# Quarter-array products in the second expert layer of a four-stage audio tower, a reordered sign copy, and new step tables

## The chip, the cores and the metric

The kernel runs on the 8 cores of one Trainium2 chip. Each core works through 4 of the 32 sequences and none talks to another. The metric is the device time in microseconds of the slowest core.

## The reference, cut to what matters

Each sequence of 512 rows and 128 channels passes through five layers:

```python
h = conv(sign(x), sign(kernel), 3 taps) -> batch norm              # 510 rows, 64 channels
h = h + softmax(ln(h) Q K^T ln(h)^T / sqrt(64)) ln(h) VO           # 8 heads of rank 32
h = h + top-1 mixture of 8 experts on gelu(ln(h) W1 + b1)          # 256 hidden
h = h + (relu(causal logits) / row count) v Wo                     # one head
h = h + routed experts(ln(h))                                      # top 2 of 6
```

The last layer is the one whose products change. With `f` the normalised rows:

```python
h1 = relu(einsum('bsd,edh->bseh', f, expert_w1) + expert_b1)       # 6 experts, 64 -> 64
h2 = relu(einsum('bseh,ehf->bsef', h1, expert_w2) + expert_b2)     # 64 -> 64, each expert its own
out = einsum('bsef,efo->bseo', h2, expert_w3) + expert_b3
```

## The kernel before, in words

Every engine runs a list of steps written out by hand, one table per engine (`PE_STEPS` for TensorE, `DVE_STEPS`, `ACT_STEPS`, `POOL_STEPS`, `SP_STEPS`). An entry such as `e2@2.1` is step `e2` of sequence 2, part 1. Within an engine the order of the table is the order of execution; between engines semaphores hold a step until what it reads is there and what it overwrites has been read. `warm@0.18` issues 18 products of an identity with itself into a scratch bank; nobody reads them (line 1329).

The steps of a sequence, in order of data: `signs` (VectorE for sequence 0, GpSimd later) takes the signs of x; `xq` turns them on TensorE (line 1383) and ScalarE copies them out of PSUM (line 789); `conv` and batch norm give `h0`; `moments1`, `centre1`, `parts1` are the first layer norm on VectorE with an inverse root on GpSimd (`root1`); `xt1` turns the rows, `z` projects a pair of heads, split by ScalarE and GpSimd into high and low f16 parts. For each of 4 head pairs and 4 row blocks, `max` computes scores for maxima (line 1307 into `m_bank`) that VectorE reduces (line 1101); `shift` turns the maxima and a DMA on SP lays them into `z_all`; `scores` (line 1460, two row halves of the array into two banks) and `exp` on ScalarE give probabilities; `ctx` (line 1476, two column halves of the array into one bank, fp32) gives contexts. `sums` and `vo` end attention, with GpSimd or VectorE adding up heads. `xt2`, `hid`, `gate`, `y` are the mixture, `xt3`, `zl`, `vl`, `lg`, `av` the causal attention, `xt4`, `rh`, `rl`, `e1`, `e2`, `o` the routed experts. Steps of different sequences are interleaved; the tail after the last attention step holds parts of `vo` to `o` of all sequences.

The six experts are held as three pairs. A pair's second-layer weights are a 128x128 block diagonal matrix (`e2_w`), its third-layer weights too (`e3_w`), both from the `wide` load. `second_layer` (`e2`) is one full-array fp32 product of a pair, 128 rows by 512 columns. The trace shows each such fp32 product as two records. ScalarE adds the bias and takes the relu (line 909), and `third_layer` (`o`) reads all three pairs.

Most TensorE steps write to one of three `g_bank`s in rotation: a step waits until the output of the step three places earlier in `BANK_STEPS` has been read (`bank_free`). At the start, weights are scaled by their peaks: `fold_heads`, `heads_peak`, `turn_head_peaks`, `heads_tops`, `spread_heads`, `heads_split` for the head projections, and `fold_model`, `weight_peaks` (lines 991 to 996), `turn_weight_peaks`, `weight_tops`, `spread_weights`, `weight_scales` for the others. SP issues all input loads in the first 7.5 us.

## Time and profile before

| | before |
|---|---|
| median of 3 runs | 294.06 us (291.78 to 295.91) |
| the profiled execution, slowest core | 296.56 us |
| its span | 294.8 us |
| spans of the cores | 288.9 to 294.8 us |
| TensorE busy | 278.4 us (94%), 2005 products |
| VectorE, ScalarE, GpSimd busy | 75%, 56%, 47% |
| products of `warm` steps | 300, 24.3 us |
| `e2` products | 24 records, 12 steps |

A busy TensorE is not TensorE at its peak: products are pipelined and their ends are modelled, so the time from one product's start to the next one's is what it takes. Two products on different parts of the array can run at the same time. The granted clock is a share of TensorE's full 2.4 GHz; 0.50 is 1.2 GHz.

### The profile page before, as it was taken

The page shows a single profiled execution, that of the slowest core. Times are in us where ns is not written, and L with a number is a line of the kernel's source. Part 1 is how long each engine was busy: PE and PEld are TensorE (multiplying, and loading weights), DVE is VectorE, ACT ScalarE, POOL GpSimd, SP SyncE. Part 2 cuts the span into 40 slices and gives each one's busy share as a digit, 9 for nine tenths or more (in the row PEclk, how much of TensorE's full clock was granted, in tenths as well). Part 3 has the DMA queues.
Part 4 walks back from the last instruction along what each step waited for, and adds up shares of the span by engine and source line. Part 5 has one row for each costly group of instructions (what it writes and reads, how often), then busy time and mean ns, then how long its engine had stood idle before and what let it go on. Part 6 is the DMA issues. An engine that isn't in the chain of part 4 may idle for free.

```text
span 294.8 us, 5720 instructions; the slowest of 8 cores (288.9 to 294.8 us)
## 1 busy us (share of the span) xinstructions
PE 278.4 (94%) x2005; PEld 138.9 (47%) x2005; DVE 220.4 (75%) x567; ACT 164.6 (56%) x279; POOL 139.3 (47%) x269
## 2 busy tenths in 40 slices
...
DMA packets 4276, 4.04 MB, mean 14 GB/s; under 512 B 3128, under 2 KB 3448, under 8 KB 4120
## 3 DMA queue, kind: packets, MB, share of 16 engines
...
q10 hardware_dynamic: 128, 0.20, 0.3%
q14 instruction: 12, 0.10, 0.1%
HBM read 3.05 MB, written 0.52 MB: 12 GB/s over the span
## 4 chain that ended last, share of the span: by engine, by line
PE 69%; DVE 20%; POOL 3%; issue 3%; DMA 2%; ACT 1%; ACTq 0%; POOLq 0%; DVEq 0%
PE g_bank L1307 27%; PE c_bank L1476 18%; PE s_bank L1460 12%; PE m_bank L1307 6%; DVE neg_max L1101 5%; DMA attn_in<-attn_pack 2%; DVE ln_stats L1040 2%; PE s_bank L1329 1%; DVE ln_moments L1043 1%; PE s_bank L1307 1%; DVE o_tmp L1268 1%; POOL vo_tmp L726 1%; DVE att_t L1203 1%; DVE ln_d L1051 1%; PE g_bank L1394 1%
## 5 line engine op out<-in xcount | busy, mean ns | idle before, releaser
L837 ACT ACTIVATE probs<-s_bank,exp_scale 128x512 f32<-128x512 f32 x128 | 81.7, 683 | 52.5 <-PE s_bank L1460 52.0
L1101 DVE TENSOR_REDUCE neg_max<-m_bank 128x2 f32<-128x1020 f32 x64 | 78.0, 1218 | 27.3 <-PE m_bank L1307 26.9
L1476 PE MATMUL c_bank<-probs,xn 128*64 128x512 f32 (+1 forms) x256 | 66.9, 619 | 0.0
L1460 PE MATMUL s_bank<-z_all,xt 64*128 64x512 f16 x384 | 52.8, 381 | 0.3
L720 POOL TENSOR_TENSOR z_all<-z_whole,z_all 128x512 f16<-128x512 f32 x16 | 18.4, 1156 | 41.5 <-ACT z_whole L812 39.9
L704 POOL TENSOR_TENSOR ln_r<-ln_var,minus_half 128x4 f32<-128x4 f32 x16 | 17.4, 1087 | 37.5 <-DVE ln_var L1045 37.5
L1460 PEld LDWEIGHTS s_bank<-z_all,xt 64*128 64x128 f16 x384 | 15.8, 95 | 31.0 <-ACT probs L837 10.5
L1307 PE MATMUL m_bank<-xt,z_all 64*128 64x510 f16 x128 | 25.0, 386 | 2.8 <-DVE neg_max L1101 2.5
L1329 PE MATMUL s_bank<-idb 128*128 128x128 bf16 x300 | 24.3, 245 | 1.6 <-POOL idb L619 1.6
L1476 PEld LDWEIGHTS c_bank<-probs,xn 128*64 128x64 f32 (+1 forms) x256 | 14.0, 136 | 24.6 <-issue 20.6
L1329 PEld LDWEIGHTS s_bank<-idb 128*128 128x128 bf16 x300 | 22.1, 112 | 5.0 <-issue 1.9
L779 ACT ACTIVATE xt<-g_bank 128x512 f16<-128x512 f16 (+1 forms) x16 | 11.3, 703 | 20.5 <-PE g_bank L1399 15.7
L1307 PEld LDWEIGHTS m_bank<-xt,z_all 64*128 64x128 f16 x128 | 6.2, 93 | 30.0 <-DVE neg_max L1101 18.5
L726 POOL TENSOR_TENSOR y_tmp<-y_tmp 128x256 f32<-128x256 f32 x14 | 10.3, 735 | 20.4 <-DVE y_tmp L1182 20.3
L1307 PE MATMUL g_bank<-vo_blocks,context 128*128 128x128 f32 x128 | 16.8, 280 | 0.0
L1307 PEld LDWEIGHTS g_bank<-vo_blocks,context 128*128 128x128 f32 x128 | 15.6, 192 | 2.2 <-issue 1.7
L729 POOL TENSOR_TENSOR o_tmp<-o_tmp 128x192 f32<-128x192 f32 x14 | 8.9, 639 | 15.2 <-DVE o_tmp L1268 15.2
L909 ACT ACTIVATE e_t<-g_bank,wide 128x512 f32<-128x512 f32 x12 | 8.2, 686 | 12.0 <-PE g_bank L1307 11.8
L1307 PE MATMUL g_bank<-mix_hi,hid_lo 128*128 128x8 f16 (+1 forms) x64 | 14.9, 273 | 0.0
L1307 PE MATMUL g_bank<-mix_lo,hid_hi 128*128 128x8 f16 (+1 forms) x64 | 14.9, 273 | 0.0
L1307 PE MATMUL g_bank<-mix_hi,hid_hi 128*128 128x8 f16 (+1 forms) x64 | 14.9, 272 | 0.0
L1182 DVE TENSOR_TENSOR y_tmp<-g_bank,gate 128x512 f32<-128x512 f32 x16 | 10.9, 689 | 4.0 <-PE g_bank L1307 2.5
...
## 6 DMA issues: line engine op xcount, KB each, us to landing
...
z_all<-shift_rows SPq DMA_DIRECT2D x16, 2.0 KB
sum_rows<-context SPq DMA_DIRECT2D x16, 4.0 KB
...
```

Source lines behind the costliest of these rows:

```text
L704: g.tensor_tensor(ln[which - 1]["r"][:], ln[which - 1]["var"][:], minus_half[:], ALU.pow).then_inc(factor_ready[which].sem, 1)
L720: g.tensor_tensor(z_all[:, k, 1, :], z_whole[k % 2][:], z_all[:, k, 0, :], ALU.subtract).then_inc(heads_lo_in.sem, 1)
L726: chain.link(pool, g.tensor_tensor(t[:, 0:4], t[:, 0:4], t[:, 4:8], ALU.add))
L729: chain.link(pool, g.tensor_tensor(t[:, 0:3], t[:, 0:3], t[:, 3:6], ALU.add))
L779: a.activation(dst(b), bank(what, b)[:].bitcast(dt)[:, 0:width], ACT.Copy).then_inc(signal_.sem, 1)
L837: a.activation(probs[m % PROBS][:], s_bank[m % 2][:], ACT.Exp, scale=exp_scale[:, h:h + 1]).then_inc(probs_ready.sem, 1)
L1101: v.tensor_reduce(neg_max[:].rearrange("p (q s t) -> p q s t", q=PAIRS, s=2)[:, p, :, t], m_pair[:, :, 0:T], axis=AX, op=ALU.max, negate=T ...
L1182: v.tensor_tensor(y_tmp[k % 2][:], bank("y", b, k)[:].rearrange("p (e d) -> p e d", e=E0), over(gate[:, k, :, None], [P, E0, D]), ALU.mult ...
L1307: last = t_.matmul(dst, lhs, rhs, start=start and n == 0, stop=n == len(pairs) - 1, skip_group_check=True)
L1329: t_.matmul(s_bank[1][:, 0:P], idb[:], idb[:], start=True, stop=True, skip_group_check=True)
L1460: last = t_.matmul(s_bank[s][:], xt1[b % 2][half(s), x_part, columns(j)], z_all[half(s), p, z_part, :], start=n == 0, stop=n == 2, skip_gr ...
L1476: last = t_.matmul(c_bank[s * D:(s + 1) * D, :], xn1[b % 2][0:keys, j, :], probs[(2 * q + s) % PROBS][0:keys, :], start=j == 0, stop=j == ...
```

## The change

Four things change.

1. `second_layer` computes each pair as two products of 64 rows by 64 columns of the array, one for each expert of the pair, without the zero blocks. For pairs 0 and 2, expert 0's output goes to partitions 0 to 63 and expert 1's to 64 to 127, as before. For pair 1 (`CROSSED`) they are swapped.
2. Since pair 1 comes out swapped, its bias and third-layer weights are loaded once more with their halves swapped, by four small DMAs behind the loads of x, and `layer2` and `third_layer` read those. Both wait for the four DMAs at sequence 0.
3. The copy of x's signs from PSUM writes its output in order of address and reads with a stride; before it read in order and wrote with a stride.
4. All five step tables are replaced. The steps are the same; their order and the `warm` counts change, from 300 products to 291. In the tail, the order of the expert steps changes in a few places: `e2@0.2` before `e1@1.0`, `xt3@2` before `y@3.1`, `av@3` behind `e1@2.2`. At the start, `fold_heads@0.0` comes before `xq@0`, VectorE's `signs@0` fourth instead of second, `moments1@1` before `heads_split@0.1` and `max@0.0`, `weight_peaks@0` behind `max@0.6`, and `turn_weight_peaks@0` behind `scores@0.3`.

The start and the tail of the tables, before and after, and the code:

```diff
 PE_STEPS
-warm@0.56 xq@0 fold_heads@0.0 spread_bn@0 conv@0 fold_heads@0.1 xq@1 warm@0.22 conv@1 turn_head_peaks@0 warm@0.15
-xt1@0 spread_heads@0 warm@0.10 z@0.0 warm@0.10 max@0.0 turn_wo@0 z@0.1 warm@0.8 max@0.1 z@0.2 warm@0.18 max@0.2
-warm@0.19 max@0.3 fold_model@0 warm@0.11 max@0.4 shift@0.0 warm@0.18 max@0.5 z@0.3 scores@0.0 turn_weight_peaks@0
-max@0.6 scores@0.1 ctx@0.0 max@0.7 scores@0.2 ctx@0.1 max@0.8 shift@0.1 xq@2 scores@0.3 max@0.9 ctx@0.2 scores@0.4
+warm@0.52 fold_heads@0.0 warm@0.4 xq@0 spread_bn@0 conv@0 xq@1 fold_heads@0.1 conv@1 warm@0.10 turn_head_peaks@0
+warm@0.23 spread_heads@0 xt1@0 warm@0.17 z@0.0 turn_wo@0 warm@0.3 max@0.0 warm@0.37 max@0.1 warm@0.19 max@0.2 z@0.1
+warm@0.4 max@0.3 z@0.2 warm@0.4 max@0.4 warm@0.3 shift@0.0 fold_model@0 z@0.3 xq@2 max@0.5 warm@0.6 scores@0.0
+max@0.6 scores@0.1 max@0.7 ctx@0.0 scores@0.2 ctx@0.1 max@0.8 shift@0.1 scores@0.3 turn_weight_peaks@0 ctx@0.2
...
-sums@3 vo@3.0 vo@3.1 y@2.3 vo@3.2 e2@0.0 e1@0.1 vo@3.3 e2@0.1 e1@0.2 xt4@1 warm@0.18 rh@1 e1@1.0 e2@0.2 rl@1 o@0.0
-xt2@3 o@0.1 hid@3 o@0.2 warm@0.16 o@0.3 e2@1.0 warm@0.17 gate@3 e1@1.1 y@3.0 y@3.1 y@3.2 y@3.3 xt3@2 e2@1.1 zl@2
-vl@2 e1@1.2 warm@0.8 lg@2.0 e2@1.2 lg@2.1 lg@2.2 lg@2.3 o@1.0 av@2 xt3@3 o@1.1 o@1.2 zl@3 warm@0.3 vl@3 warm@0.14
-lg@3.0 lg@3.1 warm@0.3 xt4@2 lg@3.2 lg@3.3 rh@2 e1@2.0 o@1.3 rl@2 e1@2.1 av@3 e1@2.2 e2@2.0 e2@2.1 e2@2.2 warm@0.13
-o@2.0 warm@0.8 xt4@3 o@2.1 rh@3 o@2.2 e1@3.0 o@2.3 rl@3 e1@3.1 e2@3.0 e1@3.2 e2@3.1 e2@3.2 warm@0.13 o@3.0 o@3.1
-o@3.2 o@3.3
+e2@0.0 e1@0.1 vo@3.3 e2@0.1 e1@0.2 xt4@1 warm@0.10 rh@1 e2@0.2 e1@1.0
+rl@1 o@0.0 xt2@3 o@0.1 hid@3 o@0.2 warm@0.16 o@0.3 e2@1.0 warm@0.15 gate@3 e1@1.1 y@3.0 xt3@2 y@3.1 y@3.2 y@3.3
+e2@1.1 zl@2 vl@2 e1@1.2 warm@0.8 lg@2.0 e2@1.2 lg@2.1 lg@2.2 lg@2.3 o@1.0 av@2 xt3@3 o@1.1 o@1.2 zl@3 warm@0.11 vl@3
+warm@0.4 lg@3.0 lg@3.1 warm@0.3 xt4@2 lg@3.2 lg@3.3 rh@2 o@1.3 e1@2.0 rl@2 e1@2.1 e1@2.2 av@3 e2@2.0 e2@2.1 e2@2.2
+warm@0.16 o@2.0 warm@0.17 xt4@3 o@2.1 rh@3 o@2.2 e1@3.0 o@2.3 rl@3 e1@3.1 e2@3.0 e1@3.2 e2@3.1 e2@3.2 warm@0.9 o@3.0
+o@3.1 o@3.2 o@3.3
 DVE_STEPS
-heads_first@0.0 signs@0 heads_first@0.1 kernel_signs@0 conv@0 moments1@0 centre1@0 heads_peak@0 parts1@0
-heads_tops@0 conv@1 heads_split@0.0 heads_split@0.1 max@0.0 moments1@1 max@0.1 max@0.2 wo_turned@0 max@0.3 shift@0.0
-max@0.4 weight_peaks@0 max@0.5 centre1@1 max@0.6 parts1@1 max@0.7 shift@0.1 max@0.8 weight_tops@0 max@0.9 max@0.10
+heads_first@0.0 heads_first@0.1 kernel_signs@0 signs@0 conv@0 moments1@0 centre1@0 heads_peak@0 parts1@0
+heads_tops@0 conv@1 heads_split@0.0 moments1@1 heads_split@0.1 max@0.0 max@0.1 max@0.2 max@0.3 wo_turned@0 shift@0.0
+max@0.4 max@0.5 centre1@1 max@0.6 weight_peaks@0 max@0.7 shift@0.1 max@0.8 parts1@1 max@0.9 weight_tops@0 max@0.10
...
+        e3_crossed = sb("e3_crossed", [P, P])
+        eb2_crossed = sb("eb2_crossed", [P, 1])
...
                 for b in range(2, B):
                     load_x(b)
+                for half in range(2):
+                    here, there = slice(half * D, (half + 1) * D), slice((1 - half) * D, (2 - half) * D)
+                    e3_lo, eb2_lo = PACK["e3"][0] + CROSSED * P, PACK["eb2"][0] + CROSSED
+                    sp.dma_start(e3_crossed[here, :], wide_pack[there, e3_lo:e3_lo + P]).then_inc(crossed_in, 16)
+                    sp.dma_start(eb2_crossed[here, :], wide_pack[there, eb2_lo:eb2_lo + 1]).then_inc(crossed_in, 16)
...
-                a.activation(xq_t[:, 0:T_IN].rearrange("c (q n) -> c n q", n=NB),
-                             bank("xq", b)[:].bitcast(BF16)[:, 0:T_IN].rearrange("c (n q) -> c n q", n=NB),
+                a.activation(xq_t[:, 0:T_IN].rearrange("c (q n) -> c q n", n=NB),
+                             bank("xq", b)[:].bitcast(BF16)[:, 0:T_IN].rearrange("c (n q) -> c q n", n=NB),
                              ACT.Copy).then_inc(x_turned_in.sem, 1)
...
+                if b == 0 and k == CROSSED:
+
+                    act.wait_ge(crossed_in, 16 * 4)
                 a.activation(e2_t[:, k, :], bank("e2", b, k)[:], ACT.Relu,
-                             bias=eb2_c[:, k:k + 1]).then_inc(layer2_in.sem, 1)
+                             bias=eb2_crossed[:] if k == CROSSED else eb2_c[:, k:k + 1]).then_inc(layer2_in.sem, 1)
...
             def second_layer(b, k):
                 pe.wait_ge(layer1_in.sem, layer1_in.at(b, k))
                 bank_free("e2", b, k)
-                product(bank("e2", b, k)[:], [(e2_w[:, k, :], e1_t[:, k, :])]).then_inc(layer2_ready.sem, 1)
+                for s in range(2):
+                    rows_, cols_ = slice(s * D, (s + 1) * D), slice(s * D, (s + 1) * D)
+                    to = slice((1 - s) * D, (2 - s) * D) if k == CROSSED else cols_
+                    last = product(bank("e2", b, k)[to, :], [(e2_w[rows_, k, cols_], e1_t[rows_, k, :])])
+                last.then_inc(layer2_ready.sem, 1)
...
             def third_layer(b, k):
                 if k == 0:
                     pe.wait_ge(layer2_in.sem, layer2_in.at(b, EP - 1))
+                    if b == 0:
+                        pe.wait_ge(crossed_in, 16 * 4)
...
-                    last = product(G[:, columns(p)], [(e2_t[:, p, columns(k)], e3_w[:, p, :])], start=False)
+                    last = product(G[:, columns(p)], [(e2_t[:, p, columns(k)],
+                                                       e3_crossed[:] if p == CROSSED else e3_w[:, p, :])], start=False)
```

## Rows read from the trace of the kernel before

**Rows 1.** The page, part 1: busy time and share of each engine.

```profile
PE 278.4 (94%) x2005; PEld 138.9 (47%) x2005; DVE 220.4 (75%) x567; ACT 164.6 (56%) x279; POOL 139.3 (47%) x269
```

**Rows 2.** Span and mean granted clock of two cores.

```profile
core 3: 289.2 us, clock 0.995
...
core 7: 294.8 us, clock 0.974
```

**Rows 3.** Core 7 by stretch: busy us and instructions per engine, PEclk, DMA share, GB/s.

```profile
10.00:12.00 2.00, 2.00 (x15) 1.66 (x15) 0.36 (x1) 1.06 (x2) 1.58 (x1) 0.50 0.97 299
...
38.00:40.00 2.00, 2.00 (x6) 0.25 (x8) 1.71 (x4) 1.20 (x2) 0.00 (x0) 0.50 0.00 0
...
100.00:120.00 20.00, 20.00 (x139) 7.16 (x139) 14.66 (x25) 12.90 (x23) 7.07 (x14) 1.00 0.01 2
```

**Rows 4.** Timeline of core 7's start: start and length in us, then the instruction.

```profile
7.42 0.17 DVE L962 COPY q_first<-attn_in 32x24 f32<-32x24 f32 x1 [7.42 <-DMA attn_in<-attn_pack]
...
8.51 0.41 DVE L1081 TENSOR_SCALAR x_sign<-x_in 128x512 bf16<-128x512 f32 x1
8.84 0.94 DVE L963 TENSOR_TENSOR attn_in<-attn_in,q_first 32x768 f32<-32x768 f32 x1
...
9.71 0.65 DVE L955 TENSOR_SCALAR k_sign<-conv_in_w 128x192 bf16<-128x192 f32 x1
...
11.60 0.82 PE L1307 MATMUL g_bank<-k_sign,xq_t 128*128 128x64 bf16 x12
...
22.16 0.61 PE L1307 MATMUL g_bank<-xt,a_w 128*128 128x512 f16 x2 [0.82 <-DVE a_w L982]
...
25.14 0.60 DVE L1040 BATCH_NORM_STATS2 ln_stats<-h 128x6 f32<-128x64 f32 x4
...
30.94 0.17 DVE L1112 TENSOR_SCALAR shift<-neg_max 128x8 f16<-128x8 f32 x1
...
32.93 1.23 DVE L993 TENSOR_REDUCE amax<-w_raw 128x1 f32<-128x256 f32 x5
...
34.08 1.29 DVE L996 TENSOR_REDUCE amax<-wide 128x1 f32<-128x1040 f32 x2
...
36.77 1.12 PE L1460 MATMUL s_bank<-z_all,xt 64*128 64x512 f16 x6
...
42.80 0.82 PE L1460 MATMUL s_bank<-z_all,xt 64*128 64x512 f16 x6
```

**Rows 5.** Timeline of core 3's start.

```profile
5.89 0.17 DVE L962 COPY q_first<-attn_in 32x24 f32<-32x24 f32 x1 [5.89 <-DMA attn_in<-attn_pack]
...
32.18 0.81 PE L1460 MATMUL s_bank<-z_all,xt 64*128 64x512 f16 x6
...
37.17 0.82 PE L1460 MATMUL s_bank<-z_all,xt 64*128 64x512 f16 x6
```

**Rows 6.** Timeline of core 7's TensorE around two context steps.

```profile
217.46 0.38 PE L1307 MATMUL g_bank<-mix_hi,hid_lo 128*128 128x512 f16 x1
217.77 1.94 PE L1476 MATMUL c_bank<-probs,xn 128*64 128x512 f32 x8
219.65 0.39 PE L1307 MATMUL g_bank<-bias_rows,ones_rows 128*128 128x512 bf16 x1
```

**Rows 7.** Timeline of core 7's TensorE at step e2@3.0.

```profile
281.93 1.02 PE L1307 MATMUL g_bank<-e_t,wide 128*128 128x512 f32 x2
282.78 0.38 PE L1307 MATMUL g_bank<-xt,w_hi 128*128 128x512 f16 x1
```

**Rows 8.** ScalarE's copies by form: busy us, mean ns, idle before.

```profile
L779 ACT ACTIVATE xt<-g_bank 128x512 f16<-128x512 f16 x12 | 7.2, 596 | 15.7 <-PE g_bank L1399 15.7
...
L789 ACT ACTIVATE xq_t<-g_bank 128x512 bf16<-128x512 bf16 x4 | 5.2, 1312 | 8.9 <-PE g_bank L1383 8.9
```

**Rows 9.** The chain of waits in the tail: start us, us, what.

```profile
222.95 6.43 PE g_bank L1307 x43
...
243.18 7.09 PE g_bank L1307 x54
...
284.30 1.14 PE g_bank L1307 x2
```

More of the change, by code:

```diff
@@ L44 @@
 EP = E1 // 2
+CROSSED = 1
 SLOTS = H0 * NB
@@ new lines @@
+shift@0.3 max@1.0 ctx@0.9 scores@0.11 max@1.1 z@1.2 ctx@0.10 max@1.2 scores@0.12 ctx@0.11 max@1.3 scores@0.13
+ctx@0.12 max@1.4 scores@0.14 ctx@0.13 shift@1.0 max@1.5 scores@0.15 ctx@0.14 z@1.3 max@1.6 scores@1.0 ctx@0.15
+max@1.7 scores@1.1 ctx@1.0 shift@1.1 max@1.8 scores@1.2 sums@0 vo@0.0 max@1.9 scores@1.3 vo@0.1 vo@0.2 scores@1.4
+ctx@1.1 vo@0.3 max@1.10 scores@1.5 ctx@1.2 max@1.11 scores@1.6 ctx@1.3 shift@1.2 conv@2 scores@1.7 max@1.12 xq@3
+ctx@1.4 scores@1.8 ctx@1.5 xt2@0 max@1.13 scores@1.9 hid@0 ctx@1.6 max@1.14 ctx@1.7 xt1@2 max@1.15 scores@1.10
@@ new lines @@
+ctx@1.8 z@2.0 gate@0 y@0.0 max@2.0 shift@1.3 y@0.1 max@2.1 scores@1.11 ctx@1.9 ctx@1.10 max@2.2 ctx@1.11 scores@1.12
+max@2.3 z@2.1 y@0.2 max@2.4 scores@1.13 y@0.3 max@2.5 scores@1.14 shift@2.0 ctx@1.12 max@2.6 scores@1.15 z@2.2
+ctx@1.13 max@2.7 scores@2.0 ctx@1.14 ctx@1.15 max@2.8 scores@2.1 ctx@2.0 max@2.9 shift@2.1 scores@2.2 sums@1 vo@1.0
+vo@1.1 max@2.10 scores@2.3 vo@1.2 xt3@0 z@2.3 max@2.11 scores@2.4 vo@1.3 conv@3 zl@0 max@2.12 scores@2.5 ctx@2.1
+ctx@2.2 ctx@2.3 scores@2.6 max@2.13 ctx@2.4 vl@0 shift@2.2 scores@2.7 ctx@2.5 ctx@2.6 max@2.14 scores@2.8 xt1@3
@@ new lines @@
+ctx@2.7 scores@2.9 max@2.15 z@3.0 lg@0.0 lg@0.1 scores@2.10 max@3.0 xt2@1 lg@0.2 shift@2.3 ctx@2.8 max@3.1
+scores@2.11 z@3.1 lg@0.3 ctx@2.9 max@3.2 scores@2.12 hid@1 max@3.3 ctx@2.10 ctx@2.11 scores@2.13 max@3.4 av@0 gate@1
+shift@3.0 scores@2.14 max@3.5 y@1.0 z@3.2 scores@2.15 max@3.6 y@1.1 scores@3.0 max@3.7 ctx@2.12 ctx@2.13 ctx@2.14
+ctx@2.15 scores@3.1 max@3.8 y@1.2 scores@3.2 max@3.9 y@1.3 shift@3.1 sums@2 max@3.10 scores@3.3 ctx@3.0 ctx@3.1
+ctx@3.2 ctx@3.3 scores@3.4 max@3.11 vo@2.0 z@3.3 vo@2.1 scores@3.5 max@3.12 vo@2.2 shift@3.2 xt4@0 ctx@3.4
```

107 lines of the change are left out of this document (47 added, 60 removed).

## The prediction, made before the changed kernel ran

> **What bounds the kernel now.** First the page's shares: TensorE 94% of the span, every other engine under 80% [rows 1]. Then the same by stretch: in the middle TensorE is busy 20.00 of 20 us [rows 3], so from about 43 us, when attention is under way, to the last sums at 222.8 only its work counts. Third, the cores: 289.2 us on core 3, 294.8 on core 7, the profiled one [rows 2]. The reader is to see where these 5.6 us lie. Attention weights land 1.53 us later on core 7 (q_first at 7.42 and 5.89); the second block of scores starts at 36.77 against 32.18, so 4.59 us are gone by then; scores@0.3 at 42.80 against 37.17, 5.63 us, the whole difference [rows 4, 5]. The rest is clock: core 7 was granted 0.50 (1.2 GHz) in 10 to 12 us, after a pause ahead of xq@0, and 0.50 again in 38 to 40 [rows 3], after TensorE stood behind turn_weight_peaks. Of 5.63, 1.53 are the landing, 3.06 the first slow stretch, 1.04 the second. Since the time is the slowest core's, the change's start is worth what it does on such a core. Last, the chain of waits in the tail: TensorE from 222.95 to 229.38, VectorE to 242.9, TensorE from 243.18 to 250.27, and a close that runs through e2@3.2 at 284.30 [rows 9].
>
> **The second expert layer.** Before, a step is one full-array fp32 product, two records; the next product follows 0.85 us after its start (281.93 to 282.78 [rows 7]). After, each of the 12 steps is two quarter products (rows and columns 0 to 63 and 64 to 127, or crossed), four records. If the two run side by side the step keeps its 0.85. The nearest rows say they do: a context step is two half-array fp32 products, four records, and two such steps take 1.94 us with the run-out of the last record [rows 6], so about 0.85 a step as issued, like one full product. Scores pairs on two row halves share time too, but go to two banks; nothing in this trace runs two row halves into one bank. Bounds for a step: 0.85 (nothing) and 1.70 (one after the other, +0.85). I take nothing, being nearest to the context rows, and keep the other end as a rival.
> What every form change costs is seen around the contexts. The last mixture product starts at 217.46 and holds 0.22 us of issue; contexts start at 217.77: 0.09 lost. At 0.85 a step they would be through at 219.47, and the next full product starts at 219.65: 0.18 lost [rows 6]. So 0.27 per visit, an estimate that holds if quarter forms change like halves. The new order has nine visits (three at sequence 0, three at 1, one at 2, two at 3), 2.4 us of TensorE work. On the path are four: e2@0.0 ahead of vo@3.3, which starts VectorE's stretch at 229.4; e2@1.1 ahead of zl@2; e2@3.0; and the visit that ends in e2@3.2, whose 1.14 us stand in the chain [rows 9]. Their entry is hidden where TensorE waits for ScalarE anyway. That gives 3 x 0.27 + 0.18 = +1.0. The other five lie beside VectorE's router and layer-norm work; if that cover fails they cost 1.3 more. A gain: crossed and straight products use different quarters, so e2@2.0 and 2.1, now adjacent with their banks free (av@3 is moved behind e1@2.2), can overlap, at most 0.85. But xt4@3 behind them waits for VectorE's chain after rl@2, so it is late by that alone; I credit 0.2. Sum of tail: **+0.8** (ends -0.6, +2.3). Fewer warm products (109 against 113 in the tail) lie in waits: nothing; uncovered, 4 x 0.08 us.
>
> **Crossed loads and waits.** Four DMA issues at 0.4 to 0.5 us each go on SP behind load_x(3), issued by 7.5; SP's next step, shift@0.0, comes at 32. They are queued behind every load that the start waits for, so nobody sooner than e2@0.1 at about 230 reads them. ScalarE's and TensorE's waits for them are fulfilled by then; behind ScalarE's wait would stand e2@0.1 and all later copies. Cost 0; if the queue stood still, a wait of 1 us at most could not reach past 32.
>
> **The copy of x's signs.** It takes 1312 ns four times, while a copy of the same size that writes in order takes 596 [rows 8]. Writing in order now, but reading PSUM in strides, it costs between 0.60 (the write was the whole reason) and 1.31 (the read is as dear); no row excludes more, and I keep 1.7 as the far end. I take 0.65, since the form of the output is then that of the fast row. Copies 2 and 3 lie in ScalarE's idle time; only those of sequences 0 and 1 count, inside the next part.
> The Trainium skill (SBUF — State Buffer, Door 1: The DMA port swizzle) says SBUF lines are 16 bytes with full speed at two hits a line, PSUM lines 8 bytes, and strided PSUM access slow for matmuls. By that rule the old 8-byte write stride was free and the new 256-byte read stride is not, and the copy would stay at 1.31 or grow, which is the far end already kept. The 1312 ns row with its strided write speaks against the first half.
>
> **The start, walked on core 7.** VectorE: signs@0 stood second (8.51) and now follows the second heads_first (0.94) and kernel_signs (0.65): done at about 10.65, +1.7 [rows 4]. But conv@0 began at 11.60 for other reasons (fold_heads and spread_bn in front); fold_heads@0.0 now comes first, in time that was idle, and the copy is 0.65 shorter: conv@0 about 11.9, +0.3. xt1@0 then stands behind 33 warm products and spread_heads@0 instead of 15 products; z@0.0 about +0.7 (22.9). moments1@1 (0.60 and 0.38 and small ones, 1.25) moves ahead of max@0.0, but out of the place before max@0.1: shift@0.0 at 31.8, +0.9. In exchange weight_peaks (1.23 for five reduces, 1.29 for two, with its copy 2.7) moves from before max@0.5 to behind max@0.6, and turn_weight_peaks on TensorE behind scores@0.3. scores@0.1, which stood behind it until 36.77, then waits for ScalarE's two exponentials alone: about 36.8, and TensorE has no pause after it, so the second slow stretch (1.04) need not come. scores@0.3: 41.8, **-1.0**. Ends: -2.5 (the first slow stretch is shorter too, half of 3.06) and +1.5 (signs late by 1.7, no clock gained). On a core like 3, VectorE alone bounds the start, and the same walk gives +0.4 there.
>
> **The loop.** The same steps in another order. Changes between row-halved, column-halved and full forms fall from 173 to 168 between scores@0.0 and ctx@3.15; 5 x 0.1 = **-0.5** (ends -1, +1.5, the latter if VectorE's max steps, delayed by weight_peaks, hold TensorE). Moved z, xt and conv steps issue what they issued, and their DMAs (shift, sums, rows on SP) pass queues that are idle between them.
>
> **Sum** against this execution's own 296.56 us (span 294.8 and 1.8 around it): +0.8 - 1.0 - 0.5 = -0.7, 295.9. It ran 2.5 above the median of the three, 294.06, so the forecast is **293.4**, chance 0.55, own range 290.5 to 296.5 (the ends of three parts seldom meet).
>
> **Rivals.** (1) Two row halves do not share a bank: 1.70 a step. Place: e2@0.0, 1.1, 3.0, 3.1 with 3.2, each on the path, 0.85 apiece and 0.65 for 3.1; and at sequence 2 three steps push o@2.0 and xt4@3 by 2. It decides as soon as a step takes over 1.1 us. 3 x 0.85 + 0.85 + 0.65 + 2 = 6.0 above the forecast: 299.4, slower than before. For it: no row shows the pattern; against: the bank takes two column halves at once, and these products write different partitions. 0.12. The Trainium skill (TensorEngine Tiling (Array Packing), Restrictions and Gotchas) says that different row tiles cannot access the same PSUM bank at the same time, and that is exactly what these steps ask for.
> (2) The late signs and the gaps after them keep the clock low through the 37 warm products ahead of max@0.1: 37 x 0.05 more, and the x path +1.0: start +1.9 instead of -1.0: 296.3. For: the pause ahead of xq@0 stays; against: fold_heads fills part of it. 0.17.
> (3) The start becomes core 3's on all cores: of core 7's 4.1 us of clock 3.5 come back, less 0.4 of the longer path: start -3.1 instead of -1.0, about 291.3. For: no block behind weight peaks; against: the pause after the first warm products depends on the landing. 0.12.
> (4) The change does not act (copy as before, nothing overlaps, cover for all visits): 294.1, inside the forecast's range. 0.04.
>
> **Numbers.** 2%, 5.9 us, is about what a measurement of this kernel can tell from no change. No case but an extreme of (3) reaches 288.2: faster 0.05. (1) with its uncovered visits passes 299.9 in under half of its cases, other mishaps add a little: slower 0.08. Same 0.87. Range **289.8 to 298.3**: it takes in the own range, rivals 2 and 3, and leaves out most of (1).
>
> **What would show it.** e2 records: a step's start to the next product's at 0.85 plus 0.27 where forms change (1.7 would be rival 1); e2@2.1 starting with 2.0. The sign copy at 0.65. scores@0.3 on the slowest core near 41.8, TensorE not pausing at 34 to 36. Between scores@0.3 and the last sums the same length within 1.5. The forecast is wrong if the slowest core's start moves by over 2.5 either way, or a quarter-array step costs more than its visit.

## The result: 1.1% slower, and the profile after

The changed kernel takes 296.95 us (median of 16 runs, 296.27 to 298.57) against 294.42 us for the kernel before on the same chip: 1.0108 times as long, 95% interval [1.0082, 1.0134]. I had forecast 0.7 us less than before. The profiled execution took 296.84 us. In some executions of any of these kernels the cores of one die run much slower (up to 336 us for the kernel before); ratios and shares of cores below leave such executions out, medians of a run do not.

The page after, parts 1 and 2 (counterpart of [rows 1]):

```profile
span 295.1 us, 5751 instructions; the slowest of 8 cores (290.7 to 295.1 us)
...
PE 279.7 (95%) x2020; PEld 135.7 (46%) x2020; DVE 220.8 (75%) x567; ACT 161.9 (55%) x279; POOL 140.1 (47%) x269
...
PEclk9789669999999999999999999999999999999999
```

Span and mean granted clock of three cores after (counterpart of [rows 2]):

```profile
core 1: 290.7 us, clock 0.991
...
core 4: 290.8 us, clock 0.991
core 5: 295.1 us, clock 0.969
```

TensorE's shares say nothing; the clock row does. A slice is 7.4 us, and slices 2, 3, 5 and 6 (7 to 22 and 30 to 44 us) show a digit under 9: they were granted less than full speed. But clock is not all: even core 1, at 0.991, ends at 290.7, later than core 3 before, whose data landed 0.21 us later. So the two are compared first. VectorE's and GpSimd's timeline of core 1 after, start and length in us:

```profile
5.68 0.17 DVE L975 COPY q_first<-attn_in 32x24 f32<-32x24 f32 x1 [5.68 <-DMA attn_in<-attn_pack]
...
17.01 0.17 DVE L961 TENSOR_SCALAR sigma<-c_bank 128x8 f32<-128x8 f32 x1 [0.57 <-PE c_bank L1320]
...
18.35 0.61 DVE L1053 BATCH_NORM_STATS2 ln_stats<-h 128x6 f32<-128x64 f32 x4
...
19.49 0.55 DVE L990 SCALAR_TENSOR_TENSOR a_nrm<-s_bank,rsigma 128x384 f32<-128x384 f32 x1
...
20.47 1.12 DVE L994 TENSOR_SCALAR exp_scale<-sigma 128x8 f32<-128x8 f32 x1
21.60 0.56 DVE L995 TENSOR_TENSOR a_w<-a_nrm,a_w 64x384 f16<-64x384 f32 x1
22.19 1.22 DVE L1114 TENSOR_REDUCE neg_max<-m_bank 128x2 f32<-128x1020 f32 x1
...
28.69 0.94 DVE L1125 TENSOR_SCALAR shift<-neg_max 128x8 f16<-128x8 f32 x1
...
20.41 1.16 POOL L730 TENSOR_TENSOR z_all<-z_whole,z_all 128x512 f16<-128x512 f32 x1 [6.85 <-ACT z_whole L822]
28.45 1.16 POOL L730 TENSOR_TENSOR z_all<-z_whole,z_all 128x512 f16<-128x512 f32 x1
```

The same of core 3 before, with q_first at 5.89 [rows 5]:

```profile
16.19 0.17 DVE L948 TENSOR_SCALAR sigma<-c_bank 128x8 f32<-128x8 f32 x1
...
17.53 0.56 DVE L977 SCALAR_TENSOR_TENSOR a_nrm<-s_bank,rsigma 128x384 f32<-128x384 f32 x1
...
18.52 0.17 DVE L981 TENSOR_SCALAR exp_scale<-sigma 128x8 f32<-128x8 f32 x1
...
19.29 1.22 DVE L1101 TENSOR_REDUCE neg_max<-m_bank 128x2 f32<-128x1020 f32 x1
...
26.34 0.17 DVE L1112 TENSOR_SCALAR shift<-neg_max 128x8 f16<-128x8 f32 x1
```

From q_first to the first maximum: 13.40 us before, 16.51 after. The 3.11 are three pieces. sigma comes 1.03 later behind q_first (11.33 against 10.30), waiting for TensorE; where these 1.03 come from is read below. moments1@1 now stands between the two head splits, 18.35 to 19.49: 1.14. And exp_scale, 8 columns wide, takes 1.12 instead of 0.17: 0.95. It started 0.06 us after a GpSimd operation and ended with it (21.57), and the shift does the same at 28.69 (0.94 instead of 0.17). Behind the first maximum some of it comes back: 6.50 to the shift's start instead of 7.05. From there to scores@0.3 both kernels take 10.8 us, though no weight maxima (2.7 us) stand ahead of max@0.5 any more. TensorE on core 1 after:

```profile
34.21 0.82 PE L1473 MATMUL s_bank<-z_all,xt 64*128 64x512 f16 x6 [0.91 <-ACT probs L847]
...
39.48 0.82 PE L1473 MATMUL s_bank<-z_all,xt 64*128 64x512 f16 x6
```

scores@0.3 stands at 39.48, 33.80 behind q_first; core 3 before needed 31.28 [rows 5]. **The start lost 2.5 us between the best cores of the two kernels.** They are not quite alike in clock: core 1 after was granted 0.61 and 0.53 in the two stretches from 12 to 16 us, core 3 before 1.00 throughout. Against cores 0 and 4 before, which were low for as long between 10 and 16 us, the start lost 1.7 and 2.2 us, by the first exponential of scores@0.3 (34.7 behind q_first after, 33.0 and 32.5 before).

What held sigma can be read on the same two cores, VectorE's last step ahead of it and TensorE's idle matmuls; core 1 after, then core 3 before:

```profile
15.49 0.15 DVE L956 TENSOR_TENSOR peak<-id,top 8x8 f32<-8x8 f32 x1
14.48 2.11 PE L1342 MATMUL s_bank<-idb 128*128 128x128 bf16 x23
```

```profile
15.21 0.15 DVE L943 TENSOR_TENSOR peak<-id,top 8x8 f32<-8x8 f32 x1
13.34 1.00 PE L1329 MATMUL s_bank<-idb 128*128 128x128 bf16 x15
```

The peak already stands 0.49 later behind q_first (9.81 against 9.32), as the first convolution's rows are read 0.51 later. The other 0.54 lie behind the peak, which waited for the 23 idle matmuls to end at 16.59.

The rest, between cores 1 of the two kernels (q_first at 5.6 and 5.7), by ScalarE's exponentials, the first one of scores@0.3 and the first one of scores@3.15, before and after:

```profile
37.75 1.27 ACT L837 ACTIVATE probs<-s_bank,exp_scale 128x512 f32<-128x512 f32 x2 [0.71 <-PE s_bank L1460]
210.35 1.27 ACT L837 ACTIVATE probs<-s_bank,exp_scale 128x512 f32<-128x512 f32 x2 [0.47 <-PE s_bank L1460]
```

```profile
40.34 1.27 ACT L847 ACTIVATE probs<-s_bank,exp_scale 128x512 f32<-128x512 f32 x2 [0.49 <-PE s_bank L1473]
211.59 0.69 ACT L847 ACTIVATE probs<-s_bank,exp_scale 128x512 f32<-128x512 f32 x1 [1.16 <-PE s_bank L1473]
```

Between them lie 172.6 us before, 171.3 after; from the second to the end 78.5 and 79.1. So +2.5 - 1.3 + 0.6 = +1.8, which is 288.9 to 290.7. The median lost 2.5; the other 0.7 is put down to the second thing, the clock of the slowest cores. After, three of the eight cores (0, 2 and 5) were granted 0.50 for some 10 us from about 31 us and lost 2.5 us by it (core 0 ends at 293.3, core 4, whose data landed later, at 290.8); before, no core had a stretch of over 4 us there.

The expert layer and the copy, core 5 after (counterparts of [rows 7 to 9]; the last two lines are the chain of waits):

```profile
226.86 1.08 PE L1320 MATMUL g_bank<-e_t,wide 64*64 64x512 f32 x4
227.87 0.39 PE L1320 MATMUL g_bank<-xt,w_hi 128*128 128x512 f16 x1
...
271.93 2.05 PE L1320 MATMUL g_bank<-e_t,wide 64*64 64x512 f32 x12
273.92 1.07 PE L1342 MATMUL s_bank<-idb 128*128 128x128 bf16 x16
...
L799 ACT ACTIVATE xq_t<-g_bank x4: 592/598/600, 9.3 to 96.7; 128x512 bf16<-128x512 bf16 x4
...
222.69 6.68 PE g_bank L1320 x45
...
280.92 4.81 PE g_bank L1320 x24
```

A step is 1.01 us from its start to the next product's, and three of them in a row take 1.99. The copy takes 598 ns, from 1312.

### The profile page after: what moved, and what is told of

The parts are those of the page before. It is cut to its first block, busy times and chain, and to the rows that moved or that the text cites. A ratio compares the mean times of both kernels' runs of the same rounds, so it can differ in the third digit from the quotient of the medians.

```text
span 295.1 us, 5751 instructions; the slowest of 8 cores (290.7 to 295.1 us)
## 1 busy us (share of the span) xinstructions
PE 279.7 (95%) x2020; PEld 135.7 (46%) x2020; DVE 220.8 (75%) x567; ACT 161.9 (55%) x279; POOL 140.1 (47%) x269
## 4 chain that ended last, share of the span: by engine, by line
PE 80%; DVE 12%; issue 2%; ACT 2%; DMA 2%; POOL 1%; ACTq 0%; POOLq 0%; DVEq 0%
PE g_bank L1320 30%; PE c_bank L1489 21%; PE s_bank L1473 16%; PE m_bank L1320 6%; DVE neg_max L1114 2%; PE s_bank L1342 2%; DMA attn_in<-attn_pack 2%; DVE ln_stats L1053 1%; DVE o_tmp L1281 1%; PE g_bank L1412 1%; PE g_bank L1459 1%; POOL x_sign L722 1%; DVE ln_moments L1056 1%; DVE attn_in L976 1%; DVE part_sum L1148 1%
## 5 line engine op out<-in xcount | busy, mean ns | idle before, releaser
L1489 PE MATMUL c_bank<-probs,xn 128*64 128x512 f32 (+1 forms) x256 | 66.1, 617 | 0.0
L1473 PE MATMUL s_bank<-z_all,xt 64*128 64x512 f16 x384 | 53.6, 386 | 1.3 <-ACT probs L847 1.0
L1473 PEld LDWEIGHTS s_bank<-z_all,xt 64*128 64x128 f16 x384 | 15.4, 95 | 31.6 <-ACT probs L847 13.5
L1342 PEld LDWEIGHTS s_bank<-idb 128*128 128x128 bf16 x291 | 21.2, 113 | 6.5 <-issue 3.5
L736 POOL TENSOR_TENSOR vo_tmp<-vo_tmp 128x256 f32<-128x256 f32 x14 | 10.5, 748 | 12.5 <-DVE vo_tmp L1140 12.5
L1140 DVE TENSOR_TENSOR vo_tmp<-g_bank,inv_sums 128x512 f32<-128x512 f32 x16 | 11.0, 689 | 6.5 <-PE g_bank L1320 6.4
L817 ACT ACTIVATE z_all<-g_bank 128x512 f16<-128x512 f32 x16 | 9.6, 598 | 9.8 <-PE g_bank L1320 9.8
```

What stands on the lines that cost most here:

```text
L736: chain.link(pool, g.tensor_tensor(t[:, 0:4], t[:, 0:4], t[:, 4:8], ALU.add))
L817: a.activation(z_all[:, k, 0, :], bank("z", b, k)[:], ACT.Copy, scale=ZS).then_inc(heads_hi_in.sem, 1)
L1140: v.tensor_tensor(vo_tmp[k % 2][:], bank("vo", b, k)[:].rearrange("p (h d) -> p h d", h=H0), over(inv_sums[b % 2][:, :, k:k + 1], [P, H0, ...
L1342: t_.matmul(s_bank[1][:, 0:P], idb[:], idb[:], start=True, stop=True, skip_group_check=True)
L1473: last = t_.matmul(s_bank[s][:], xt1[b % 2][half(s), x_part, columns(j)], z_all[half(s), p, z_part, :], start=n == 0, stop=n == 2, skip_gr ...
L1489: last = t_.matmul(c_bank[s * D:(s + 1) * D, :], xn1[b % 2][0:keys, j, :], probs[(2 * q + s) % PROBS][0:keys, :], start=j == 0, stop=j == ...
```

## The experiments

"Low share" is the share of cores, over all compared runs, whose mean clock over the span was under 0.976, which only a core with a long low stretch reaches. "Fastest" is the shortest span of any core. Before has 294.4 to 294.9 us, 288.3 and 0.02.

| kernel | median us | ratio to before | fastest | low share |
|---|---|---|---|---|
| changed kernel | 296.95 | 1.0108 [1.0082, 1.0134] | 289.6 | 0.36 |
| tables_old | 295.72 | 1.0023 [0.9982, 1.0065] | 288.9 | 0.06 |
| tables_new_only | 296.76 | 1.0084 [1.0051, 1.0118] | 289.7 | 0.45 |
| start_old | 293.74 | 0.9968 [0.9931, 1.0006] | 287.5 | 0.03 |
| moments_back | 293.97 | 0.9973 [0.9946, 1.0001] | 288.3 | 0.00 |
| signs_back | 296.20 | 1.0043 [1.0009, 1.0078] | 288.9 | 0.28 |
| both_undone | 293.62 | 0.9972 [0.9938, 1.0006] | 287.6 | 0.00 |
| warm_more | 295.00 | 0.9988 [0.9957, 1.0018] | 289.9 | 0.00 |
| scale_early | 294.76 | 1.0016 [0.9988, 1.0044] | 288.9 | 0.04 |
| copy_only | 295.28 | 1.0016 [0.9972, 1.0061] | 288.4 | 0.07 |
| best | 295.39 | 1.0022 [0.9979, 1.0064] | 288.3 | 0.03 |
| best2 | 296.88 | 1.0069 [1.0037, 1.0101] | 288.5 | 0.08 |
| best2_warm | 294.44 | 1.0002 [0.9969, 1.0035] | 289.7 | 0.00 |
| before_warm | 293.18 | 0.9986 [0.9951, 1.0021] | 289.7 | 0.00 |
| after_warm | 294.95 | 1.0032 [0.9993, 1.0071] | 289.7 | 0.00 |
| start_old_warm | 292.46 | 0.9952 [0.9922, 0.9981] | 288.6 | 0.00 |
| **both_warm** | **291.60** | **0.9935 [0.9905, 0.9964]** | 288.1 | 0.00 |

### Tables or code

tables_old is the changed code with the five old step tables, tables_new_only the old code with the new tables.

> The changed code (quarter products, crossed loads, in-order copy) with all five old step tables. Theory A (the loss sits in the new order of the start): about as fast as before, between -0.5 and +1.5 us; scores@0.3 on a core with a clear clock at 37 to 38 us as before, tail 0.6 to 1 us longer for the visits of the quarter form. Rival B (quarter products, the four loads or the new copy cost what was lost): 2 to 3 us slower than before, with the loss in the tail or ahead of 10 us.

> The old code (full-array products, old copy of the signs) with the new tables. Theory A: slower than before by 2 to 3.5 us, as the changed kernel is, or 0.6 more, since the copies of the signs take 1.31 instead of 0.60 us on the path of the start. Rival B: as fast as before or faster.

The loss goes with the tables: 1.0084 with them alone, 1.0023 without them (an interval that holds 1). The exponentials say which part of a kernel belongs to what: the loop takes 171.6 us with the new tables alone and 172.6 with the new code alone, the end 78.7 and 79.1. So 1.0 of the loop's 1.3 us comes from the order by itself; the other 0.3 comes only with new order and new code together, and which part of the code gives it was not separated. The new code costs 0.6 at the end in the old order (79.1 against 78.5) and 0.4 in the new (79.1 against 78.7); it is put down to the quarter products, the only part of it that adds work there.

### Which part of the tables

start_old is the changed kernel with the old order up to scores@0.3, max@0.8, xq@2 and vo_first@0, the new behind. moments_back moves one step:

```diff
-heads_split@0.0 moments1@1 heads_split@0.1 max@0.0 max@0.1
+heads_split@0.0 heads_split@0.1 max@0.0 moments1@1 max@0.1
```

> The changed kernel with the old order up to scores@0.3 on every engine, the new order behind it. Theory A: the start's 2.5 us (clear clock) and up to 3 us of slow clock come back: 3 us faster than the changed kernel, 1 faster than before, since the new order of the attention loop is 1.3 us shorter. Rival C (the loss lies in the clock of a denser stream of products, wherever it begins): slow clock at 26 to 40 us stays and the time stays within 1 us of the changed kernel's.

> The changed kernel with one VectorE step put back: moments1@1 behind max@0.0 instead of ahead of heads_split@0.1. Theory A1 (the delay of the first maxima is this step's 1.15 us and the 0.95 us that the exp_scale operation then waits beside GpSimd's subtraction of z's high part): max@0.0 starts 2 us sooner, scores@0.3 between 1 and 2 us sooner, the whole 1 to 2 us faster than the changed kernel. Rival A2 (the start waits for TensorE's order and the late signs): max@0.0 sooner, but scores@0.3 at the same time within 0.5 us and the time unchanged.

start_old takes the whole loss away and keeps the loop (171.2 us on core 6): 293.74. moments_back does nearly the same with one step, 293.97. exp_scale is back at 0.17 in it, and none of its cores had the stretch at 30 to 40 us. It gave 3.0 us in the median, more than the 2.1 that the step and exp_scale explain; the rest goes with the missing stretch on the slowest cores (low share 0.00).

### The signs

```diff
-heads_first@0.0 heads_first@0.1 kernel_signs@0 signs@0
+heads_first@0.0 signs@0 heads_first@0.1 kernel_signs@0
-warm@0.52 fold_heads@0.0 warm@0.4 xq@0 spread_bn@0
+warm@0.56 xq@0 fold_heads@0.0 spread_bn@0
```

> The changed kernel with one thing undone: the signs of x's first pair on VectorE are again made right behind the first head fold (ahead of the second fold and the convolution kernel's signs), and TensorE turns x again ahead of the first fold. All else, the statistics of pair 1 ahead of the first maximum included, is the changed kernel's. Theory A (the new start order loses, part of it by signs that come 1.1 us later): from the first quantizing operation to the first signs 1.1 us instead of 2.2, everything up to the first maximum about 1 us earlier than in the changed kernel (first maximum 15.4 us behind the first quantizing operation instead of 16.5), and less low clock at 12 to 14 us; the median falls by 1 to 1.5 us from the changed kernel's 296.9, to about 295.6. Rival B (the statistics alone set the first maximum, the signs have slack): the first maximum stays 16.5 us behind, median 296.9.

> The changed kernel with both parts of its new start undone: signs of x's first pair early again (as in signs_back) and the statistics of pair 1 behind the first maximum again (as in moments_back). Theory A (the statistics are the step on the path, the signs come next when these are gone): the first maximum falls from 16.5 us behind the first quantizing operation (changed kernel) and 14.5 to 16.3 (moments_back) to 13.4 to 14 on a core without low clock; median 293 to 293.6, that is 0.4 to 1.0 below moments_back's 293.97. Rival B (the signs have slack in every order): the first maximum stays at moments_back's 14.5 and the median at 294.0.

signs_back: the signs come 1.1 us behind q_first instead of 2.2. On core 0 the first maximum stays at 16.6, but on cores 3, 5 and 7, with a low stretch as short at 10 to 16 us, it stands at 15.9 to 16.0 (core 1 after: 16.5). Core 3:

```profile
5.48 0.17 DVE L973 COPY q_first<-attn_in 32x24 f32<-32x24 f32 x1 [5.48 <-DMA attn_in<-attn_pack]
...
16.25 0.17 DVE L959 TENSOR_SCALAR sigma<-c_bank 128x8 f32<-128x8 f32 x1 [0.55 <-PE c_bank L1318]
...
21.43 1.22 DVE L1112 TENSOR_REDUCE neg_max<-m_bank 128x2 f32<-128x1020 f32 x1
```

sigma stands at 10.77 there, against 11.33. So neither theory holds as written: of the 1.1 us of the signs about half reached the first maximum, the other half was slack. The ratio is a little lower than the changed kernel's (1.0043 against 1.0108, their intervals just apart); the low share fell too, so how much of that is the signs themselves stays open. both_undone: first maximum 13.5 behind q_first on core 7 and 14.8 on core 4, the two with the shortest low stretch. Its median is 0.35 below moments_back's, less than either can resolve. In the time the signs count little, the statistics much.

### The clock at 30 to 40 us

```diff
-z@0.1 warm@0.4 max@0.3 z@0.2 warm@0.4 max@0.4 warm@0.3 shift@0.0
+z@0.1 warm@0.12 max@0.3 z@0.2 warm@0.14 max@0.4 warm@0.8 shift@0.0
```

> The changed kernel with more of the idle matmuls that keep TensorE's clock up ahead of the first shift: 12 instead of 4 ahead of max@0.3, 14 instead of 4 ahead of max@0.4, 8 instead of 3 ahead of shift@0.0, where the changed kernel had cut them from 18, 19 and 11 of the kernel before. Theory C (the thinly fed TensorE between 26 and 31 us is why the clock fell to 0.50 from 30 to 40 us on three of eight cores): no core is granted 0.50 in that stretch, the slowest core's time to the sixth exponential is the others', and the median falls by 1.5 to 2.5 us from 296.9, to about 294.9; the fastest core's span stays within 0.5 us of 290.7 or grows by some tenths, since the added matmuls (about 50 ns each) fill waiting. Rival D (the clock falls there for what was done before or for the late first maximum itself): the same three or so cores show the stretch at 0.50 and the median stays at 296.9 or up to 0.8 above.

The expectation has the old counts wrong. By the tables the old order had 19 idle matmuls ahead of max@0.3, 11 ahead of max@0.4, none between max@0.4 and shift@0.0 and 18 ahead of max@0.5; the new one has 4, 4, 3 and none.

Core 5 by stretch (busy us and instructions of PE, PEld, DVE, ACT, POOL, then PEclk); the changed kernel, then warm_more:

```profile
28.00:30.00 2.00, 1.15 (x8) 0.52 (x8) 1.51 (x3) 1.38 (x4) 1.80 (x6) 1.00 0.00 0
30.00:32.00 2.00, 1.44 (x9) 0.96 (x9) 1.97 (x4) 0.74 (x2) 1.91 (x4) 0.80 0.00 0
...
36.00:38.00 2.00, 1.07 (x6) 0.15 (x2) 0.48 (x2) 1.25 (x3) 1.94 (x2) 0.50 0.00 0
```

```profile
28.00:30.00 2.00, 1.80 (x21) 1.16 (x20) 1.48 (x4) 1.38 (x4) 1.80 (x6) 1.00 0.00 0
30.00:32.00 2.00, 1.94 (x17) 1.29 (x18) 2.00 (x2) 0.47 (x2) 1.91 (x3) 1.00 0.00 0
...
36.00:38.00 2.00, 1.92 (x14) 0.47 (x12) 1.97 (x8) 1.27 (x2) 1.86 (x2) 1.00 0.00 0
```

TensorE was busy 1.15 and 1.44 of 2 us and then granted 0.50 (1.2 GHz) for some 10 us; with more idle matmuls it was busy 1.80 and 1.94 and stayed at 1.00 (2.4 GHz). The low share fell from 0.36 to 0.00 and the median by 2.0 us, though the fastest core gained nothing. Theory C holds, at the expected size. But being thinly fed is not enough: core 3 of the changed kernel was busy just as little in the same stretches and kept its clock.

```profile
28.00:30.00 2.00, 1.15 (x8) 0.52 (x8) 1.51 (x2) 1.38 (x4) 1.80 (x5) 1.00 0.00 0
30.00:32.00 2.00, 1.42 (x11) 0.92 (x11) 1.97 (x4) 0.75 (x2) 1.91 (x4) 1.00 0.00 0
```

So more idle matmuls remove the stretch, and which core gets it without them stays open.

### VectorE beside GpSimd

```diff
+                if k == 1:
+                    v.tensor_scalar(exp_scale[:], sigma[:, 0:H0], ...)
                 setup(v.scalar_tensor_tensor(out=a_nrm[:, h], ...
                 setup(v.tensor_copy(a_w[:, h], a_nrm[:, h]))
-                if k == 1:
-                    v.tensor_scalar(exp_scale[:], sigma[:, 0:H0], ...)
                 v.tensor_tensor(a_w[D:P, h], ...
```

> The changed kernel with one 8-column VectorE operation (the exponential's scale, 1.12 us in the changed kernel, 0.17 in the kernel before) issued three operations earlier, ahead of the second head split, so that it no longer starts after GpSimd's first z difference. Theory E (an operation of VectorE on on-chip memory that starts inside this GpSimd operation waits for its end, whichever operation it is): the scale takes 0.17 us, but the next one, the second split's last (0.56 us), starts beside GpSimd's operation on many cores and takes about 1.1 to 1.6 us instead; the first maximum comes 0.2 to 0.4 us earlier than in the changed kernel. Theory F (only this kind of operation is held up): the split's last stays at 0.56 us and the first maximum comes 0.95 us earlier, 15.5 us behind the first quantizing operation instead of 16.5; the median falls by up to 0.9 us, to 296.0.

Core 2 of scale_early, VectorE and then GpSimd:

```profile
19.64 0.17 DVE L991 TENSOR_SCALAR exp_scale<-sigma 128x8 f32<-128x8 f32 x1
...
20.70 1.44 DVE L995 TENSOR_TENSOR a_w<-a_nrm,a_w 64x384 f16<-64x384 f32 x1
...
20.56 1.16 POOL L730 TENSOR_TENSOR z_all<-z_whole,z_all 128x512 f16<-128x512 f32 x1 [6.89 <-ACT z_whole L822]
```

Theory E: the scale is back at 0.17, and the next operation takes 1.44 instead of 0.56 on seven of the eight cores. The hold-up moved, and the first maximum came 0.3 earlier (16.2 on core 2). What the expectation did not have: the shift, later in the same chain, takes 0.32 there instead of 0.94; on core 2 it starts at 28.67, ahead of GpSimd's operation at 28.93. The median fell by 2.2 us and the low share to 0.04; the idle matmuls were the same. So the long low stretch also depends on when this start's work comes, not on the number of idle matmuls alone, and why a few tenths decide it stays open.

### The copy alone

> The kernel before with only the copy of x's signs written in order. Theory: the copy falls from 1.31 to 0.60 us and the chain to the first convolution with it, but VectorE's statistics of pair 1 and the rest keep the first maximum where it was or bring it at most 0.7 us forward; ratio 0.997 to 1.000. The rival, that a shorter copy costs nothing and gains nothing because the convolution waits for other things: first maximum 13.4 us behind the first quantizing operation as before, ratio 1.000.

First maximum 13.4 to 14.2 behind q_first on the cores with early data, as before; 1.0016, no gain seen. In this order the halved copy is off the path.

### Towards a better order

best and best2 are the old code with start_old's order and the weight maxima moved back, behind max@0.6 (best) or behind shift@0.1 (best2), and their turn on TensorE (turn_weight_peaks) behind scores@0.3.

> The kernel before in its code (full-array second expert layer, old copy), with its own order up to the first scores and the changed kernel's order behind them, and the maximum over the weights on VectorE and its turn on TensorE moved behind max@0.6 and scores@0.3, as the changed kernel has them. By the theory (old start good, new loop worth 1.3 us, quarter products cost 0.4 to 0.6 us in the tail, and the 1.8 us in which TensorE stood idle at 30 to 32 us for the maximum over the weights taken away): time from the first quantizing operation to the fourth scores' exponential 32 us or less on every core, no low clock at 32 to 36 us, loop 171.3 us, tail 78.7 us, the fastest core near 287.3 us, median 291 to 292.5, ratio 0.988 to 0.994. If the new loop order needs the new start, the loop is 172.6 us as before and the ratio is 0.995 or above.

> As the kernel called best (code of the kernel before, its order up to the first scores, the changed kernel's behind), but the 2.6 us of VectorE for the maximum over the weights stand behind the second shift instead of ahead of it: max@0.4 to max@0.7, shift@0.1, weight_peaks@0, parts1@1, max@0.8. In best they stood ahead of it and TensorE waited 2.1 us for the ninth maximum. By the theory the exponentials of the fourth scores come 4.7 to 5.0 us behind those of the second instead of 6.9, 31.3 to 32 us behind the first quantizing operation, with no low clock at 32 to 36 us; loop 171.3 us, tail 78.7; fastest core near 287, median 292 to 293, ratio 0.990 to 0.995. If the maximum over the weights costs its time wherever it stands, the stretch behind grows by what this one loses, and the ratio is 0.997 to 1.002.

Both missed, by 3 to 4 us. Core 3 of best2, VectorE and then TensorE:

```profile
35.78 1.29 DVE L994 TENSOR_REDUCE amax<-wide 128x1 f32<-128x1040 f32 x2
...
37.21 0.22 PE L1444 MATMUL g_bank<-id,shift 128*128 128x128 f16 x1 [2.08 <-DVE amax L994]
```

TensorE waited 2.08 us to turn the shift. The general banks rotate in threes, and fold_model's is free only when weight_peaks has signalled: shift@0.1 is the third general step behind fold_model, so it waits for the maxima, which I had put behind the shift. The wait only went later, and with it the low clock (six cores between 36 and 43 us in place of six at 32 to 38 in start_old).

> As best2, with more of the idle matmuls at the start: 70 instead of 56 ahead of the first turn of x, 4 behind it, 4 ahead of the first convolution and 8 behind it. In the kernel before, cores whose first data land late (core 7) are granted 0.50 from 10 to 21 us and lose 3 us against core 1 by the first maximum; they set the time. If the thin feeding of TensorE between 7 and 14 us is why, the stretch at 0.50 shortens on the late cores and the slowest core's first maximum comes 1 to 2 us earlier, while early cores lose up to 0.8 us that they have to spare: median 0.5 to 1.5 below best2. If it is not, the added matmuls cost 0.3 to 1 us on every core: median up to 1 us above best2.

> The kernel before with more idle matmuls at the start (70 instead of 56 ahead of the first turn of x, 4 behind it, 4 ahead of the first convolution, 8 behind it), nothing else. In best2 these shortened the stretch of 0.50 at 10 to 19 us from five of eight cores to two and took 2.4 us off the median. Theory G (the slowest core is a late one with a long low stretch, in every order): median 1 to 2 below the kernel before's 294.4, first maximum on the slowest core at most 21 us instead of 22 to 24; early cores lose up to 0.8. Rival H (what those matmuls avoided in best2 was the later stretch at 40 to 46 us, that this kernel does not have): ratio 0.999 to 1.002.

> The changed kernel with more idle matmuls at the start (66 instead of 52 ahead of the first fold, 8 instead of 4 behind it, 4 ahead of the first convolution, 8 behind it), nothing else; those at 26 to 31 us stay few. Theory G: the stretch of 0.50 at 12 to 18 us goes on most cores, the first maximum comes 15 to 15.6 us behind the first quantizing operation instead of 16.5 to 17.9, and the median falls by 1 to 2 us to about 295.4; what is left against before_warm (about 2 us) is the order's own cost and the stretch at 30 to 40 us. Rival (the later signs and not the clock set the first maximum): median 296.9 to 297.7.

The edit in best2_warm and before_warm (after_warm likewise):

```diff
-warm@0.56 xq@0 fold_heads@0.0 spread_bn@0 conv@0 fold_heads@0.1
+warm@0.70 xq@0 warm@0.4 fold_heads@0.0 spread_bn@0 warm@0.4 conv@0 warm@0.8 fold_heads@0.1
```

In after_warm no core is low at 10 to 19 us, where all eight were; in before_warm none is either, where six were, though two are at 18 to 24, and six have a short low stretch at 32 to 38, behind turn_weight_peaks, where three had. after_warm's median is 2.0 us below the changed kernel's, best2_warm's 2.4 below best2's. before_warm gained next to nothing: 0.9986, 0.4 us, with an interval that holds 1. So theory G holds for the other two orders and is not shown for the old one. With the clock held up the first maximum stands 15.7 to 16.6 behind q_first in after_warm and 13.8 to 14.7 on the six cores of before_warm that stayed clear: medians 16.05 and 13.85, so the new order's own cost is 2.2 us there. Two cores of after_warm still had the stretch at 30 to 40.

> The code of the kernel before (full-array second expert layer, old copy), its order up to the first scores and the changed kernel's behind (the order of start_old, 293.7), with the added idle matmuls of before_warm. Loop 171.2 us and tail 78.7 us are taken from start_old and tables_new_only; by theory G the slowest core's first maximum comes 1 to 2 us earlier: median 291.5 to 292.5, ratio 0.990 to 0.994. By rival H the median is 293.0 to 293.6.

> The code of the kernel before with the order of both_undone (the changed kernel's, except early signs and statistics behind the first maximum; 293.6 with quarter products) and the added idle matmuls at the start. Against both_undone the full-array products give 0.4 us back in the tail, and by theory G the stretch of 0.50 at 10 to 18 us, which all eight cores of both_undone had, goes on most: median 291.5 to 292.5, ratio 0.990 to 0.994, and no low clock at 30 to 46 us. By rival H the median is 293.0 to 293.6.

start_old_warm came out where theory G has it: 292.46, 0.9952, 1.3 us below start_old, of which 0.4 are the full-array products. Six of its cores keep the short low stretch at 32 to 38.

both_warm is both_undone's order on the old code with those idle matmuls. VectorE on its core 1, whose q_first stands at 5.2:

```profile
18.66 0.17 DVE L979 TENSOR_SCALAR exp_scale<-sigma 128x8 f32<-128x8 f32 x1
...
19.43 1.22 DVE L1099 TENSOR_REDUCE neg_max<-m_bank 128x2 f32<-128x1020 f32 x1
```

No core of the profiled execution was granted less than full speed in any 2 us from 8 to 42; its cores end at 288.3 to 289.9. 291.6 us, 0.65% faster than before and 1.8% below the changed kernel. Its fastest core (288.1) is no faster than before's (288.3): the gain is that the slowest core is now like the fastest.

## Why the prediction was wrong

**The start** is the step that failed. I walked it on core 7 and took 1.0 off; the sum gave +0.4 for a core like 3, and measured is +2.5 there (1.7 to 2.2 where the clock at 10 to 16 us was alike). Three terms of it:
- moments1@1 I placed "out of the place before max@0.1", a swap at no cost. Before max@0.1 it stood beside TensorE's products for the next maxima; ahead of max@0.0 nothing stands beside it. It cost 1.14 us at the first maximum, of which 0.55 came back by the shift; moments_back shows that the step is worth most of the loss.
- exp_scale's 0.95 I could not have summed from its row, 0.17; the shift's 0.77 is of the same kind. The operation beside it was in the trace (GpSimd's z difference of 1.16 us, 0.8 us behind exp_scale on core 3), and moving VectorE's chain by 1.1 slid one under the other. The Trainium skill (SBUF — State Buffer, SBUF: two separate sides) says that VectorE and GpSimd share a port pair as an exclusive lock: whichever starts first has it for the whole instruction, and the other blocks; on VectorE's side that goes for operations in a two-port mode or with two inputs in SBUF. The traces agree: 0.17 to 1.12, 0.56 to 1.44, and the maxima, which read PSUM, stay at 1.22 beside the same operations.
- The signs I had late by 1.7 and conv@0 by 0.3; the signs came 1.1 later and the peak behind conv@0 0.49, and signs_back, with sigma 0.56 sooner, gives that back. The other 0.54 of sigma's 1.03 stands behind TensorE's 23 idle matmuls ahead of spread_heads, which took 2.11 us at a partly halved clock where 15 before took 1.00. I had counted the 33 in a row ahead of xt1@0, but gave sigma no term for them.

**The clock.** I took the weight maxima's pause as the cause of core 7's second slow stretch and forecast that it "need not come". That pause went, but the idle matmuls ahead of max@0.3, max@0.4 and max@0.5 were cut from 19, 11 and 18 to 4, 4 and none (3 more stand ahead of shift@0.0) in the same edit, and I costed only those in the tail. The stretch came on three of eight cores and was 10 us long. TensorE did pause for scores@0.1 as well, 0.91 us on core 1 and 1.00 on core 5; and scores@0.3 stands at 43.89 on the slowest core, not at 41.8. Rival 2 (late signs and gaps keep the clock low, 296.3) was nearest to the time, but in part by luck: it had the loss of clock in the 37 idle matmuls ahead of max@0.1, at 20 to 22 us, where core 1 was granted 1.00, and 1.0 for the signs, which cost about half of that. Rival 3, the start of core 3 everywhere, was the opposite of what happened.

**The second expert layer** went as forecast. A step kept its 0.85: 1.01 with 0.16 for one side of the visit, against 0.85 + 0.18. Three steps in 1.99 us show the overlap of straight and crossed products, 0.56 less than 3 x 0.85. So e2@2.0 and e2@2.1 overlapped nearly whole, where I credited 0.2 of 0.85. Forecast for the tail +0.8, measured +0.6, of which 0.4 goes with the code and 0.2 with the order. The crossed loads cost nothing that shows: with the old tables the first maximum stands at 13.4 behind q_first on clear cores, as before. Rival 1 fell: six quarter products on two row halves, two to a bank, in 1.99 us; one after the other they would have taken 5.1. Of the Trainium skill's rule that different row tiles cannot access the same PSUM bank at the same time (TensorEngine Tiling (Array Packing), Restrictions and Gotchas) nothing is seen here, where they write different partitions.

**The copy** was right at 0.60 against 0.65; it reads PSUM with a stride of 256 bytes as fast as the row of [rows 8] reads it in order, so the rule I weighed against it does not bear on it. No gain of it shows in the time (copy_only).

**The loop** was under-sized: -0.5 by counting form changes, -1.3 measured, -1.0 with the tables alone. The sign was right; neither the form changes nor what gave the rest was tested.

**The setting against the median.** I took a span of 294.8 on core 7 as the base. The time of this kernel is that of the unluckiest of eight cores, and its clock decides who that is.
